# Thirty transposes of the identity ahead of TensorE's first convolution matmul

## The chip, the core and the metric

The kernel runs on one core of a Trainium2 chip. The metric is the device time of one execution in microseconds (us). Before the change three runs took 349.12, 352.05 and 352.96 us: the median is 352.05 us.

## What the kernel must compute

Input x has 8 batches of 128 rows of 256 channels, and there is a context of the same shape. Two layers each add a mixer and a feed-forward part to x, both scaled by the tanh of a gate:

```
x = x + tanh(g_xattn[0]) * gated_long_convolution(ctx, ctx, layernorm(x), ssm_kernel, D)
x = x + tanh(g_ffn[0])   * mixture_64_experts_top6(layernorm(x), ...)      # capacity 128
x = x + tanh(g_xattn[1]) * wkv_recurrence(time_decay, time_first, layernorm(x), ctx)
x = x + tanh(g_ffn[1])   * mixture_8_experts_top2(layernorm(x), ...)
```

The convolution of the first line takes, for each head, the outer product k (x) v of 8 by 8 channels at each position, convolves it along the positions with the head's taps, adds D times itself, and multiplies with the normalised x, summed over 8 channels:

```
kv  = einsum('bhil,bhjl->bijhl', k_, v_)
out = causal_conv(kv, ssm_kernel) + kv * D
out = einsum('bijhl,bhil->bjhl', out, q_)
```

## The kernel before, in words

Every engine has its own program, written out by hand, and the engines meet at semaphores. 128 rows lie on the 128 partitions.

**The opening.** SyncE starts the loads: the padded taps, the first half of x (xs), the first taps' windows (tz, a Toeplitz block of 128 by 256 for each head), the context (cr), the small vectors (small, which hold D), the rest of these, and then 6.4 MB of weights in eight parts (w_raw). GpSimd (POOL) makes the constants (ident, tri, anti, ones; lines 496 to 507). VectorE (DVE) takes the layer-norm statistics of x, then adds D to the taps' windows (patch, line 1096) and makes one of the outer products (line 388). POOL makes the other outer products z (line 388). ScalarE (ACT) normalises x into qn (its rows are named oc, line 697), TensorE (PE) transposes qn (q_turn, through turn, line 837), and ACT copies the transposes to qt (line 684).

**The convolution.** It has 32 units conv(k), in the order of k. An even unit is two matmuls (line 874), an odd one is four (lines 876 and 877), each of 128 by 128 by 256 in float32. The trace shows two rows for each of these matmuls and one for a transpose. DVE multiplies each unit's result with qt (line 1121) and sums it (line 1128). TensorE issues conv(0) and conv(1), the four transposes q_turn(0) to q_turn(3), conv(2) to conv(5), q_turn(4) to q_turn(7), and conv(6) to conv(17). Then the first half's result is turned (o_turn) and added to x, and the remaining units are spread over the first expert groups. conv(k) waits for its z (z_pool or z_dve), for its taps (patched or toep_in), and from k = 4 on for the DVE product of three units before (prod_ok), whose bank it takes.

**The experts.** Then TensorE works through the expert groups: up (line 968) and down (line 1001), each as three matmuls of split halves (w_hi, w_lo, hT_hi, hT_lo). The low halves of the first layer's weights, w_lo, come by eight accumulating transfers that POOL starts in its program order (line 526). The gates of the tokens go out to memory (gate_rows) and come back spread over the partitions (G), where POOL or DVE multiplies them in (POOL: av, line 558).

The first lines of TensorE's program read:

```
pe.wait_ge(const_ok, 5)          # POOL's constants are there
def q_turn(b): ...
for k in range(HALF + 2):
    if k in Q_TURN: ...four q_turn...
    conv(k)
```

Of the kernel before, what the change touches and what calls it, by code (L numbers as in the profile page):

```python
# [12 lines left out]
P = 128  # L13
# [12 lines left out]
Z_DVE = ((0, 1),)  # L26
PATCHED = 2
Q_TURN = (2, 6)
SPARE = 412


# [158 lines left out]
def build(nc, small_d, x, ctx_t, ctx_rev, conv_pad, w0, w1, taps_d, gate_d, out):  # L190
    es = ExitStack()
    with es:
        def sb(name, shape, dt=F32, stack=es):
            return stack.enter_context(nc.sbuf_tensor(name, shape, dt))

        def pb(name, shape):
            return es.enter_context(nc.psum_tensor(name, shape, F32))
# [16 lines left out]
        ident = sb("ident", [P, P])  # L214
# [66 lines left out]
        mask = sb("mask", [P, TB, E1])  # L281
        sb("spare", [P, SPARE])
        sil = sb("sil", [P, 2, 2, TOK])
# [23 lines left out]
        M1 = pb("M1", [P, 512])  # L307
# [527 lines left out]
        def _(pe):  # L835
            def turn(dst, src):
                return pe.transpose(dst, src, ident[:])  # L837

            pe.wait_ge(const_ok, 5)

            def q_turn(b):
                s, i = divmod(b, HB)
                pe.wait_ge(qn_ok, b + 1)
                if s == 1:
                    pe.wait_ge(qT_ok, i + 1)
                for t in range(NT):
                    mm = turn(M[i][:, t * P:(t + 1) * P], qn[s][:, i, t * P:(t + 1) * P])
                mm.then_inc(qT_ps, 1)

            def conv(k):  # L850
                v, t = divmod(k, NT)
                hp = v % HPAIRS
                if v < PATCHED:
                    pe.wait_ge(patched, 2 * (v + 1))
                elif v < HPAIRS:
                    pe.wait_ge(toep_in[2 if hp < 4 else 3], 16)
                by_vector = z_by_vector(v, t)
                if (v, t) in Z_DVE:
                    pe.wait_ge(z_dve, by_vector)
                else:  # L860
                    pe.wait_ge(z_pool, k + 1 - by_vector)
                if HALF + 4 <= k < HALF + 6:
                    pe.wait_ge(qT_ok, B)
                elif k >= HALF + 6:
                    pe.wait_ge(prod_ok, k - 1)
                elif k >= 4:
                    pe.wait_ge(prod_ok, k - 3)
                for h in range(2):
                    def of(a):
                        return a.rearrange("p (b h c) -> p b h c", h=2, c=HD * HD)[:, :, h, :]  # L870

                    tap, bank = tz[:, 2 * hp + h], of(Y[bank_of(k)])
                    if t == 0:
                        mm = pe.matmul(bank, tap[:, 0:P], of(z[:, 0, v % ZR]), start=True, stop=True)  # L874
                    else:
                        pe.matmul(bank, tap[:, P:2 * P], of(z[:, 0, v % ZR]), start=True, stop=False)  # L876
                        mm = pe.matmul(bank, tap[:, 0:P], of(z[:, 1, v % ZR]), start=False, stop=True)  # L877
                mm.then_inc(conv_ps, 1)
# [11 lines left out]
            for k in range(HALF + 2):  # L890
                if k in Q_TURN:
                    for i in range(HB):
                        q_turn(HB * Q_TURN.index(k) + i)
                conv(k)
# [573 lines left out]
```

## Time and profile before

| what | value |
|---|---|
| median of three runs | 352.05 us |
| the profiled execution's own time | 350.21 us |
| its span, first to last instruction | 348.5 us |
| PE busy | 326.9 us, 94% of the span |
| DVE busy | 216.7 us, 62% |
| POOL busy | 207.6 us, 60% |
| ACT busy | 178.8 us, 51% |

The span is shorter than the execution's own time by 1.71 us, which lies around the instructions. The busy share of PE is that of modelled ends: rows of back-to-back matmuls overlap, so the distance between starts tells more than a row's length. PE means matmuls, PEld the loading of their stationary operand. A queue's name with a q (SPq, POOLq) is that engine's sequencer.

### The profile page before, as it was taken

The numbers are of one execution on the slowest core, as the hardware profiler recorded it, in microseconds if no ns is written. First come the engines' busy times: TensorE is split into PE (matmuls) and PEld (weight loads), VectorE is DVE, ScalarE is ACT, GpSimd is POOL, SyncE is SP. The second block draws the span as 40 slices with busy tenths as digits, with TensorE's granted clock in tenths as the row PEclk, the third lists the DMA queues.
The fourth block names the chain that finished last, engine by engine and source line by source line (L and its number), as shares of the span: only waits on it lengthen the run. The fifth ranks groups of instructions, "written<-read, shape, count | busy, mean of one in ns | idle before, by whom it ended". The sixth has DMA issues, their size and how long they took to land.

```text
span 348.5 us, 6957 instructions
## 1 busy us (share of the span) xinstructions
PE 326.9 (94%) x2596; PEld 317.6 (91%) x2596; DVE 216.7 (62%) x435; ACT 178.8 (51%) x284; POOL 207.6 (60%) x221
## 2 busy tenths in 40 slices
PE   0999999997899999999999999999899899999996
PEld 0788889986799999999999999999899899999996
DVE  3699999565432656987688664778268833522353
ACT  1569377351356249643676449563585325532222
POOL 3988689160985366927486667997585345323210
PEclk9999999999999999999999999999999999999999
DMA  7998999844532204220256652222021123031200
GB/s 206 377 415 281 192 184 191 172 133 156 202 116 68 62 0 99 64 60 32 65 155 182 194 163 55 62 63 51 27 61 32 54 56 84 23 93 40 52 30 32
DMA packets 26865, 39.95 MB, mean 115 GB/s; under 512 B 4112, under 2 KB 22480, under 8 KB 26832
## 3 DMA queue, kind: packets, MB, share of 16 engines
q1 hardware_dynamic: 25648, 32.93, 31.5%
q0 software_dynamic: 1152, 6.55, 9.9%
q8 instruction: 21, 0.34, 0.4%
q14 instruction: 12, 0.10, 0.1%
q10 hardware_dynamic: 32, 0.02, 0.0%
HBM read 38.12 MB, written 1.37 MB: 113 GB/s over the span
## 4 chain that ended last, share of the span: by engine, by line
PE 70%; DVE 9%; issue 8%; DMA 4%; POOL 4%; ACT 3%; SPq 1%; DVEq 0%; ACTq 0%; POOLq 0%
PE U L968 37%; PE DN L1001 22%; PE U L874 3%; PE U L876 2%; PE M L837 2%; PE U L877 2%; DMA gate_rows<-gts 2%; POOL av L558 2%; DVE oc L1128 2%; DMA small<-in_small 1%; PE M L921 1%; DVE prod L1121 1%; DVE bst L1149 1%; DVE sa L1282 1%; DVE sil L1234 1%
## 5 line engine op out<-in xcount | busy, mean ns | idle before, releaser
L968 PE MATMUL U<-xT_hi,w_hi 128*128 128x256 f32 x488 | 127.1, 283 | 0.0
L968 PE MATMUL U<-xT_hi,w_lo 128*128 128x256 f32 x488 | 125.2, 280 | 0.0
L567 POOL TENSOR_TENSOR hT_lo<-av,hT_hi 128x512 fp32r<-128x512 f32 x55 | 75.6, 1374 | 62.1 <-ACT hT_hi L782 62.0
L968 PE MATMUL U<-xT_lo,w_hi 128*128 128x256 f32 x488 | 96.7, 280 | 0.0
L968 PEld LDWEIGHTS U<-xT_hi,w_hi 128*128 128x128 f32 x488 | 92.0, 189 | 0.6
L968 PEld LDWEIGHTS U<-xT_hi,w_lo 128*128 128x128 f32 x488 | 92.1, 189 | 0.2
L968 PEld LDWEIGHTS U<-xT_lo,w_hi 128*128 128x128 f32 x488 | 74.3, 188 | 0.0
L782 ACT ACTIVATE hT_hi<-av 128x512 fp32r<-128x512 f32 x60 | 37.9, 632 | 61.6 <-PE DN L1001 59.5
L1234 DVE TENSOR_TENSOR sil<-G,U 128x512 f32<-128x512 f32 x44 | 30.1, 683 | 58.2 <-PE U L968 58.1
L1001 PE MATMUL DN<-w_hi,hT_hi 128*128 128x256 f32 (+1 forms) x248 | 64.0, 291 | 1.2 <-DVE xs L1249 1.2
L1001 PE MATMUL DN<-w_lo,hT_hi 128*128 128x256 f32 (+1 forms) x248 | 61.5, 281 | 0.0
L1001 PEld LDWEIGHTS DN<-w_hi,hT_hi 128*128 128x128 f32 (+1 forms) x248 | 46.8, 189 | 2.3 <-issue 2.0
L1001 PEld LDWEIGHTS DN<-w_lo,hT_hi 128*128 128x128 f32 (+1 forms) x248 | 46.7, 188 | 0.0
L1001 PE MATMUL DN<-w_hi,hT_lo 128*128 128x256 f32 (+1 forms) x248 | 39.7, 280 | 0.0
L588 POOL TENSOR_TENSOR w_lo<-w_raw,w_hi 128x512 fp32r<-128x512 f32 x21 | 29.1, 1386 | 16.1 <-ACT w_hi L795 16.0
L388 POOL TENSOR_TENSOR z<-cr 128x512 f32<-128x512 f32 x31 | 33.0, 1134 | 7.9 <-DMA cr<-in_ctx_rev 5.4
L763 ACT ACTIVATE U<-U 128x512 f32<-128x512 f32 x44 | 25.6, 581 | 20.7 <-PE U L968 20.6
L1237 DVE TENSOR_TENSOR av<-sil,U 128x512 f32<-128x512 f32 x44 | 30.2, 687 | 7.6 <-ACT U L763 3.4
L1001 PEld LDWEIGHTS DN<-w_hi,hT_lo 128*128 128x128 f32 (+1 forms) x248 | 33.9, 189 | 0.0
L1245 DVE TENSOR_TENSOR av<-sil,U 128x512 f32<-128x512 f32 x16 | 10.9, 682 | 24.5 <-PE U L968 14.7
L1128 DVE TENSOR_REDUCE oc<-prod 128x64 f32<-128x512 f32 x32 | 21.4, 675 | 0.0
L874 PE MATMUL U<-z,tz 128*128 128x256 f32 x40 | 11.3, 408 | 9.5 <-DVE tz L1096 9.5
(145 smaller groups left out, 471.4 us busy)
## 6 DMA issues: line engine op xcount, KB each, us to landing
G<-gate_rows SPq DMA_DIRECT2D x136, 64.0 KB, 2.1
w_raw<-in_w SPq DMA_DIRECT2D x8, 800.0 KB, 14.0
w_lo<-in_w POOLq DMA_DIRECT2D x8, 800.0 KB, 9.1
w_raw<-in_w SPq DMA_DIRECT2D x10, 512.0 KB, 4.3
G<-gate_rows SPq DMA_DIRECT2D x16, 128.0 KB, 3.2
xs<-in_x SPq DMA_DIRECT2D x2, 512.0 KB, 5.4
tz<-taps_with_d SPq DMA_DIRECT2D x1, 1024.0 KB, 9.1
ct<-in_ctx_t SPq DMA_DIRECT2D x4, 256.0 KB, 5.5
```

The lines of the kernel that those rows point to most:

```text
L388: engine.tensor_tensor(z[:, t, v % ZR].rearrange("p (g j i) -> p g j i", j=HD, i=HD), rows.unsqueeze(3).to_broadcast(whole), rows.unsqueez ...
L567: pool.tensor_tensor(hT_lo[:, q % 2], av[:, q % AVR], hT_hi[:, q % 2].bitcast(F32), ALU.subtract).then_inc(hT_lo_ok, 1)
L588: pool.tensor_tensor(lo, raw, hi.bitcast(F32), ALU.subtract).then_inc(s1_lo, 1)
L763: act.activation(gate, gate, ACT.Silu).then_inc(sil_ok, 1)
L782: act.activation(hT_hi[:, q % 2].rearrange("p j k -> p (j k)"), av[:, q % AVR].rearrange("p j k -> p (j k)"), ACT.Copy).then_inc(hT_hi_ok, 1)
L874: mm = pe.matmul(bank, tap[:, 0:P], of(z[:, 0, v % ZR]), start=True, stop=True)
L968: mm = pe.matmul(dst, w[:, col + t * step:col + t * step + P], xp[:, n % 2, t, :], start=(i == 0), stop=(i == len(parts) - 1))
L1001: mm = pe.matmul(DN[:, i, 0:C], h[0:rows, q % 2, j, i * P:(i + 1) * P], w[0:rows, at:at + C], start=(g == 0 and k == 0 and (j, w) == parts ...
L1128: dve.tensor_reduce(oc[s][:, t, :, hp * 2 * HD:(hp + 1) * 2 * HD], prod[:, k % PR].rearrange("p (b r i) -> p b r i", b=HB, i=HD), AX.X, AL ...
L1234: dve.tensor_tensor(t, G[:, i % GR].rearrange("p j k -> p (j k)"), value, ALU.mult).then_inc(t_ok, 1)
L1237: dve.tensor_tensor(to, t, gate, ALU.mult).then_inc(av_ok, 1)
L1245: dve.tensor_tensor(to, t, value, ALU.mult).then_inc(av_ok, 1)
```

## The change

A constant WARM = 30 is added, and right behind TensorE's first wait (for the constants that POOL makes) stand thirty transposes of the identity. Their results go to the four 128-column quarters of the accumulator bank M1 in turn, and nobody reads them: no semaphore is signalled by them and no other engine waits for them. M1 is written again by q_turn(1), on the same engine. No other instruction of any engine is changed or moved; the lines behind the new ones are numbered higher by one to three.

```diff
@@ -26,6 +26,7 @@
 Z_DVE = ((0, 1),)
 PATCHED = 2
 Q_TURN = (2, 6)
+WARM = 30
 SPARE = 412
 
@@ -837,6 +838,8 @@
                 return pe.transpose(dst, src, ident[:])
 
             pe.wait_ge(const_ok, 5)
+            for i in range(WARM):
+                turn(M1[:, i % 4 * P:(i % 4 + 1) * P], ident[:])
 
             def q_turn(b):
                 s, i = divmod(b, HB)
```

## Rows read from the trace of the kernel before

**Rows 1.** The page: PE's busy share, its granted clock in 40 slices, the chain.
```profile
PE 326.9 (94%) x2596; PEld 317.6 (91%) x2596; DVE 216.7 (62%) x435; ACT 178.8 (51%) x284; POOL 207.6 (60%) x221
...
PEclk9999999999999999999999999999999999999999
...
PE 70%; DVE 9%; issue 8%; DMA 4%; POOL 4%; ACT 3%; SPq 1%; DVEq 0%; ACTq 0%; POOLq 0%
```

**Rows 2.** PE's waits, whole span: line, releaser, us in total, times, longest.
```profile
PE U L874 <- DVE tz L1096: 9.5, 1, 9.5
PE DN L837 <- DVE oc L1128: 3.0, 1, 3.0
PE M L837 <- ACT xn L730: 1.8, 2, 1.3
...
PE DN L874 <- DVE prod L1121: 0.9, 1, 0.9
```

**Rows 3.** Chain of waits, 9 to 22 us: start, length, what, and rows (x).
```profile
9.54 2.05 PE U L874 x4
11.58 0.85 PE U L876 x2
...
14.14 0.51 PE U L877 x2
14.65 0.44 PE M L837 x4
...
15.53 0.87 PE U L874 x4
16.39 0.43 PE U L876 x2
```

**Rows 4.** Timeline, 0 to 22 us: start, length, engine, line, what.
```profile
2.04 0.28 POOL L507 TENSOR_SCALAR_AFFINE_SELECT anti<-anti 128x128 f32<-128x128 f32 x1
...
9.36 0.68 DVE L388 TENSOR_TENSOR z<-cr 128x512 f32<-128x512 f32 x1
...
10.13 2.07 ACT L697 ACTIVATE oc<-xs,nbq,rsq 128x256 f32<-128x256 f32 x4 [5.67 <-POOL nbq L533]
...
10.97 4.03 POOL L388 TENSOR_TENSOR z<-cr 128x512 f32<-128x512 f32 x4
...
15.98 2.08 ACT L697 ACTIVATE oc<-xs,nbq,rsq 128x256 f32<-128x256 f32 x4
...
16.23 1.29 DVE L1121 TENSOR_TENSOR prod<-U,qt 128x512 f32<-128x512 f32 x2 [2.13 <-ACT qt L684]
...
16.78 6.04 POOL L388 TENSOR_TENSOR z<-cr 128x512 f32<-128x512 f32 x6
```

**Rows 5.** PE's timeline, 75 to 93 us: the first transposes behind its longest later wait.
```profile
80.95 1.09 PE L837 MATMUL DN<-ident,oc 128*128 128x128 f32 x8 [2.96 <-DVE oc L1128]
```

**Rows 6.** All transposes onto M by ident: ns min/median/max, first and last start.
```profile
L837 PEld LDWEIGHTS M<-ident,oc x16: 138/141/142, 14.3 to 37.6; 128*128 128x128 f32 x16
L837 PE MATMUL M<-ident,oc x16: 272/272/273, 14.5 to 37.7; 128*128 128x128 f32 x16
```

**Rows 7.** DVE's timeline, 24 to 27 us.
```profile
24.21 0.69 DVE L1121 TENSOR_TENSOR prod<-U,qt 128x512 f32<-128x512 f32 x1 [0.15 <-PE U L877]
...
25.41 0.68 DVE L1121 TENSOR_TENSOR prod<-U,qt 128x512 f32<-128x512 f32 x1
```

**Rows 8.** DMA issues of the taps at 7.19 and 8.15 us: KB, us to landing.
```profile
tz<-taps_with_d SPq DMA_DIRECT2D x1, 512.0 KB, 5.8
...
tz<-taps_with_d SPq DMA_DIRECT2D x1, 1024.0 KB, 9.1
```

**Rows 9.** Chain of waits, 58 to 95 us.
```profile
61.87 6.77 DMA gate_rows<-gts
```

**Rows 10.** Timeline of POOL, 60 to 100 us, with its idle time in brackets.
```profile
72.05 1.27 POOL L558 TENSOR_TENSOR av<-av,G 128x512 f32<-128x512 f32 x1 [1.66 <-DMA G<-gate_rows]
...
86.74 1.29 POOL L567 TENSOR_TENSOR hT_lo<-av,hT_hi 128x512 fp32r<-128x512 f32 x1 [8.90 <-ACT hT_hi L782]
```

## The prediction

> **What bounds the kernel now.** I read the page first: TensorE is busy for 94% of the span, the next engine for 62%, and the chain of work that ended last runs over PE for 70% of it [rows 1]. Then PE's waits over the whole span: apart from 9.5 us at the very start its longest are 3.0 us in one piece, 1.8 in two and 0.9 in one [rows 2]. So from 9.54 us on TensorE is nearly always at work, and whatever it does sooner at the start can reach the end, if the engines that feed it move too. Third the chain of the opening [rows 3], which shows what this change is about. From 9.54 us the rows of 256 columns come at 0.85 us for two, that is 0.43 us each; from about 14.2 us on the same rows take 0.43 us for two, or 0.215 us each. The factor is two, the ratio of TensorE's two levels, 1.2 and 2.4 GHz. The page's clock row stands at 9 all along [rows 1], so the level is read here from the spacing and not from that row. Before the rise TensorE had done nothing until 9.54 us and then 4.6 us of matmuls without a gap.
>
> **The change, step by step.**
>
> *When the transposes run.* TensorE's first wait is for POOL's five constants, the last of which ends at 2.04 + 0.28 = 2.32 us [rows 4]. conv(0) starts at 9.54 us, released by DVE's patch of the taps [rows 2, 3]. That leaves 7.2 us in which TensorE does nothing. Four transposes take 0.44 us at the high level [rows 3], 0.11 each, so at the low one twice as much, 0.22. Thirty take 3.3 us at the high level and 6.6 us at the low one. All at the low level they end at 8.9 us, 0.6 us ahead of conv(0). If the rise comes after 4.6 us of them, as it did after 4.6 us of matmuls, 21 run low, 9 high, and they end at 2.3 + 4.6 + 1.0 = 7.9 us; then 1.6 us are idle. PE's wait of 3.0 us further on did not cost the high level: the eight transposes right behind it take 1.09 us, of which 0.27 is the last one's own length, so they stand 0.12 us apart at most [rows 5, 6]. So I take 1.6 us as too short to lose it. The transposes themselves therefore cost nothing: the wait for the taps covers them. Nobody waits for their results, and what is queued behind them on TensorE is conv(0), which can't start earlier anyway.
>
> *What the high level saves.* Low: conv(0) 2.05 us, then three pieces of 0.85 and one of 0.51, 5.11 us up to the first q_turn at 14.65 [rows 3]. High: conv(0) 0.87 us and four pieces of 0.43 [rows 3], 2.59 us. The difference is 2.52 us; I take off some 0.1 us for the filling of the array behind an idle time, which the 2.05 us hold too. TensorE is then 2.4 us early at q_turn(0): 12.2 instead of 14.65 us.
>
> *Does every feeder allow it?* Each is compared with PE's new time, its old start less 2.4. Behind 15.53 us an even and an odd unit together take 0.87 + 4 x 0.43 = 2.59 us and the second four q_turn another 0.87 [rows 3], which gives the old starts of conv(4), q_turn(4), conv(6), conv(8) and conv(10): 18.1, 20.7, 21.6, 24.2 and 26.8.
> - z(0,1) by DVE ends at 10.04 us [rows 4]; conv(1) needs it at about 10.5.
> - qn(0) to qn(3) by ACT end at 12.20 us [rows 4]; q_turn(3) comes at about 12.9. A margin of 0.7.
> - POOL's first four z end at about 12.0, 13.0, 14.0 and 15.0 us (4.03 us for four) [rows 4]; conv(2) to conv(5) start at about 13.1, 14.0, 15.7 and 16.6. Enough.
> - The taps for conv(4) land at 7.19 + 5.8 = 13.0 us, those for conv(8) at 8.15 + 9.1 = 17.3 [rows 8], ahead of 15.7 and 21.8.
> - qn(4) to qn(7) end at 18.06 us [rows 4] and won't end sooner, since POOL's scales release them; q_turn(4) comes at 18.3. This is the thinnest margin, 0.2 us, though q_turn(4) wants only the first of the four.
> - POOL's next six z run from 16.78 to 22.82 us [rows 4], one a microsecond; conv(6) at 19.2 wants the first at 17.8, conv(10) at 24.3 the fifth at 21.8.
> - DVE's first product waits for qt, that is for PE's transposes and ACT's copies (2.13 us idle, start 16.23) [rows 4]. ACT can start the copies at about 12.6 and DVE, free at 14.1 by then, gains 16.23 - 14.1 = 2.1 us. It then has a product and a sum each 1.2 us [rows 7], against 2.59 / 2 = 1.3 us for a unit on PE [rows 3], and at 24.21 us it was already waiting for PE [rows 7]. So the missing 0.3 us are made up in a few units, and DVE is 2.4 us early as well.
>
> *What is late next.* The one place that does not move with PE is the return of the gates: the write of gate_rows takes 6.77 us from 61.87 us [rows 9], behind the last accumulating weight transfers. Those are started by POOL in its order, which follows PE and moves too, but the DMA engines may not finish them 2.4 us sooner. If nothing there moved, POOL's first multiplication with G would still start at 72.05 us, and POOL afterwards is idle for 8.90 us up to 86.74 [rows 10]. That idle time covers a delay of 2.4 us: cost nothing, and if that cover were gone, at most 2.4 us, the whole gain.
>
> **The sum.** The profiled execution took 350.21 us. 350.21 + 0 (the transposes, covered) - 2.4 = 347.8 us. The median of the three runs is 352.05, 1.84 above the profiled one, so for a median I forecast 352.05 - 2.4 = 349.6 us, which is 0.7% less. The bounds of the step: nothing gained, and 2.52 gained.
>
> **A rule against it.** No row before 9.54 us shows what transposes alone do to the level; every other transpose of the trace has matmuls ahead of it, those at 14.65 us too, which run 0.11 us apart [rows 3]. The Trainium skill, "TensorE: Matmul & The Clock Gate", section on the PE-mode transpose, says that the full rate does not engage for transpose mode, since such work does not count as busy in the same way. By that the sum would be 350.21 + 0 - 0, no gain.
>
> **The rivals.**
> - *The forecast* (0.60): transposes raise the level as matmuls do; conv(0) starts at the high one. 349.6 us.
> - *Transposes do not count* (0.26): they run at 0.22 us each, end at 8.9 us, and conv(0) starts low as before and rises 4.6 us later. Time as before, 352.05. For it: in the trace only matmuls, which multiply, stand ahead of the rise. Against it: transposes use the same two instructions as matmuls, load the same stationary 128 columns in 141 ns and stream for 272 ns [rows 6].
> - *A part only* (0.09): the level rises in the middle of conv(1), or the early work is given back where qn(4) to qn(7) or the gates are late [rows 4, 9]. About half, 350.9 us.
> - *They overrun* (0.05), the one on the other side: it decides from 7.2 / 30 = 0.24 us a transpose, and the low level is estimated at 0.22. If a load and its matmul did not overlap, one would take 0.14 + 0.27 = 0.41 us [rows 6], thirty 12.4 us, and conv(0) would start at 14.7 instead of 9.54: at the high level it and conv(1) would end at 17.3 instead of 14.65, 2.7 us late, 354.7 us; if the level is low as well, 5.2 us late or more, 357 us. Against it: four transposes in a row take 0.44 us, not 1.64 [rows 3].
>
> **How the numbers follow.** The likeliest gives 349.6. The three runs before spread from 349.12 to 352.96, so a median of the changed kernel can lie 2 us to either side. The forecast's own range is 347.4 to 351.6. The whole one takes in the case without gain: 347.0 to 352.9; left out are the overrun and the ends of the spread. About 1% is what a measurement of this kernel can tell from no change. The expected 0.7% lies below that, so within 1% holds most of it, 0.78: the forecast with most of its chance, no gain and half a gain. Faster by over 1%, 0.17, comes from the forecast with a lucky median. Slower by over 1%, 0.05, from the overrun and an unlucky median of the second case.
>
> **What would show it.** In the changed profile: 30 rows of transposes from 2.3 us; whether their spacing falls from 0.22 to 0.11 us and when; their end before 9 us; conv(0) still at about 9.5 us, its rows at 0.215 us from the start; q_turn(0) at 12.2 us; DVE's first product at about 14.1 instead of 16.23; PE's later waits as long as before, each 2.4 us earlier. A spacing of 0.43 us in conv(0) would speak for the second case; a start of conv(0) after 10 us for the fourth; PE waits between 12 and 20 us that were not there for the third.

## The result and the profile after

The changed kernel takes 349.71 us, the median of 20 runs, against 351.26 us for 20 runs of the kernel before. The ratio is 0.9947, with a 95% interval of 0.9921 to 0.9973: 0.5% faster, by 0.3 to 0.8%. The profiled execution took 348.56 us with a span of 346.8; before it was 350.21 and 348.5.

The opening. From the timeline of the changed kernel: start, length, engine, line, what, and in brackets the idle time before it.

```profile
2.38 5.27 PE L838 MATMUL M<-ident 128*128 128x128 f32 x30 [2.38 <-POOL anti L508]
...
8.92 0.60 DVE L1099 SCALAR_TENSOR_TENSOR tz<-anti,small,tz 128x128 f32<-128x128 f32 x2
```

And from its chain of waits (start, length, what, rows):

```profile
9.57 1.13 PE U L877 x4
10.71 0.43 PE U L879 x2
...
12.00 0.43 PE U L880 x2
12.43 0.44 PE M L838 x4
```

The thirty transposes run from 2.38 to 7.65 us, inside the idle time. DVE's patch of the taps starts at 8.92 us (8.83 before), and conv(0) at 9.57 instead of 9.54 us. Behind its first row, conv(0) and the whole of conv(1) have the spacing of the high level, 0.43 us for two, where [rows 3] has 0.85. The first q_turn comes at 12.43 us instead of 14.65: 2.22 us gained. (On the timeline, which goes by starts, it is 12.27 against 14.49 us.)

The end has only 1.7 us of these. In this pair of traces the loss can be placed. These are PE's longest waits in the changed kernel (line, releaser, us in total, times, longest):

```profile
PE DN L838 <- DVE oc L1131: 3.5, 1, 3.5
PE M L838 <- POOL anti L508: 2.4, 1, 2.4
PE U L877 <- DVE tz L1099: 1.9, 1, 1.9
```

All others are as in [rows 2]; the first has grown from 3.0 to 3.5 us. It is the wait in front of o_turn(2), which starts at 79.32 us, while [rows 5] has 80.95: 1.63 us sooner. DVE releases it. On the way there DVE has two short operations on the routing scores. This is DVE's timeline before, and POOL's:

```profile
72.86 0.54 DVE L1172 TENSOR_SCALAR sc<-es 128x128 f32<-128x128 f32 x1 [0.46 <-ACT es L740]
...
76.61 1.30 DVE L1199 TENSOR_SCALAR maskb<-left 128x128 bf16<-128x128 f32 x1
```

```profile
75.29 2.54 POOL L558 TENSOR_TENSOR av<-av,G 128x512 f32<-128x512 f32 x2
```

And these are the same of the changed kernel, DVE and then POOL:

```profile
70.81 0.98 DVE L1175 TENSOR_SCALAR sc<-es 128x128 f32<-128x128 f32 x1 [0.46 <-ACT es L741]
...
75.00 1.30 DVE L1202 TENSOR_SCALAR maskb<-left 128x128 bf16<-128x128 f32 x1
```

```profile
70.44 1.26 POOL L559 TENSOR_TENSOR av<-av,G 128x512 f32<-128x512 f32 x1 [2.19 <-DMA G<-gate_rows]
...
73.68 2.53 POOL L559 TENSOR_TENSOR av<-av,G 128x512 f32<-128x512 f32 x2
```

Read the ends. POOL's first multiplication with the gates ends at 73.32 us before [rows 10] and 71.70 after; DVE's sc ends at 73.40 and 71.79. POOL's next two end at 77.83 and 76.21; DVE's maskb ends at 77.91 and 76.30. Each time DVE ends 0.08 or 0.09 us behind POOL, however early it began. So DVE starts sc 2.05 us sooner and ends it 1.61 us sooner. The 1.61 us come from the gates: their write starts 2.23 us sooner but takes longer, as the chain of the changed kernel shows beside the 6.77 us of [rows 9]. Whether it takes longer because of the change, one pair of traces cannot tell; the experiments come back to it.

```profile
59.64 7.39 DMA gate_rows<-gts
```

### The profile page after: what moved, and what is told of

Read it like the earlier page. It is cut to its first block, busy times and chain, and to the rows that moved or that the text cites. A ratio compares the mean times of both kernels' runs of the same rounds, so it can differ in the third digit from the quotient of the medians.

```text
span 346.8 us, 7017 instructions
## 1 busy us (share of the span) xinstructions
PE 329.9 (95%) x2626; PEld 321.0 (93%) x2626; DVE 217.1 (63%) x435; ACT 178.9 (52%) x284; POOL 207.5 (60%) x221
## 4 chain that ended last, share of the span: by engine, by line
PE 70%; DVE 9%; issue 8%; DMA 4%; POOL 4%; ACT 3%; SPq 1%; DVEq 0%; ACTq 0%; POOLq 0%
PE U L971 37%; PE DN L1004 22%; PE M L838 2%; PE U L877 2%; PE U L880 2%; PE U L879 2%; DMA gate_rows<-gts 2%; POOL av L559 2%; DVE oc L1131 2%; DMA small<-in_small 1%; PE M L924 1%; DVE prod L1124 1%; DVE bst L1152 1%; DVE sa L1285 1%; DVE sil L1237 1%
## 5 line engine op out<-in xcount | busy, mean ns | idle before, releaser
L771 ACT ACTIVATE sil<-U 128x512 f32<-128x512 f32 x16 | 9.5, 594 | 17.4 <-PE U L971 17.1
```

The lines of the kernel that those rows point to most:

```text
L771: act.activation(sil[:, q % 2].rearrange("p j k -> p (j k)"), gate, ACT.Silu).then_inc(sil_ok, 1)
```

## The experiments

Theory A: the transposes raise TensorE's level; 2.2 us are gained in the opening; about 0.6 us of it are lost because the gates come back only 1.6 us sooner and DVE has to let POOL's multiplications pass. The rival (theory B) puts either the rise or the loss elsewhere. "o_turn(2)" below is where TensorE stands after DVE's release; the rest of the program is the same from there in all kernels.

**Thirty matmuls in place of the transposes.**

```diff
-                turn(M1[:, i % 4 * P:(i % 4 + 1) * P], ident[:])
+                pe.matmul(M1[:, i % 4 * P:(i % 4 + 1) * P], ident[:], ident[:], start=True, stop=True)
```

> The thirty transposes are replaced by thirty ordinary matmuls of the identity with itself, 128 by 128 by 128 in float32. Theory A (transposes raise TensorE's clock as matmuls do): the same opening, conv(0) at about 9.6 us with its first units' rows 0.215 us apart, q_turn(0) at 12.4 us, end as after the change. Theory B (it is not the transposes, or not they alone, that raised it): matmuls show another rise or another spacing in conv(0). A matmul of float32 has two rows for one of a transpose, so thirty may end later than 9.6 us: two rows of 0.21 us at the low level and 0.11 at the high one give 2.4 + 3.3 + 22 x 0.22 = 10.5 us, and then conv(0) starts about 1 us late.

Measured, one run: 348.98 us, span 347.2. PE's timeline:

```profile
2.38 9.11 PE L842 MATMUL M<-ident 128*128 128x128 f32 x60 [2.38 <-POOL anti L508]
11.33 1.03 PE L877 MATMUL U<-z,tz 128*128 128x256 f32 x4
```

The sixty rows overrun the taps, conv(0) starts 1.8 us late and not 1 us as expected, and runs at the high level: matmuls raise it too. The end hardly shows it: o_turn(2) starts at 79.63 us, 0.31 us behind the changed kernel, though the first q_turn is 1.65 us behind (13.92 against 12.27 us on the timeline). DVE shows why:

```profile
72.39 0.77 DVE L1175 TENSOR_SCALAR sc<-es 128x128 f32<-128x128 f32 x1 [0.46 <-ACT es L741]
76.37 0.23 DVE L1202 TENSOR_SCALAR maskb<-left 128x128 bf16<-128x128 f32 x1
```

maskb takes 0.23 us here. It falls into a gap between two of POOL's multiplications, which end at 76.33 and start again at 77.00 us. A later start paid off by luck of phase.

**Fifteen transposes.**

```diff
-WARM = 30
+WARM = 15
```

> Fifteen transposes in place of thirty. They end at about 2.4 + 15 x 0.165 = 4.9 us, before the 5.6 us at which the spacing fell in the changed kernel, and 4.7 us of idle time follow. Theory A (the clock rises after a stretch of work and falls back in idle time): conv(0) at the low spacing, q_turn(0) near 14.6 us, end as before the change. Theory B (any work in the opening is enough): conv(0) at the high spacing, q_turn(0) at 12.4 us.

Measured, one run: 351.35 us, span 349.6. The table by stage (from:to, us, PE busy, granted clock, DMA share, GB/s) reads:

```profile
8.00:9.00 1.00, 0.00 (x0) 1.00 1.06 327
9.00:10.00 1.00, 0.89 (x4) 0.91 1.07 344
10.00:11.00 1.00, 1.00 (x4) 0.50 1.10 351
11.00:12.00 1.00, 1.00 (x3) 0.50 1.08 352
12.00:13.00 1.00, 1.00 (x4) 0.50 0.96 338
13.00:14.00 1.00, 1.00 (x8) 0.89 1.04 370
```

Theory A in the main, but not its time: the first q_turn comes at 13.49 us on the timeline and not near 14.6, since conv(0) did not start low. The transposes end at 5.84 us and 3.3 us of idle time follow. conv(0) begins at the high level, then the record falls to 0.50 and stays there for 3.3 us. The rows are 0.43 us apart there. This shows two things: fifteen transposes alone had raised the level (else there would be nothing to fall), and the idle time lost it again. In the trace of the changed kernel, where 1.9 us were idle, it held. The end was expected as before the change and came 1.1 us later (span 349.6 against 348.5): the level fell a second time at 81 us, of which more below. The two falls make this run's mean granted clock 0.990.

**Eighty transposes.** WARM = 80.

> Eighty transposes, to price the overrun. Twenty at the low level until 5.6 us and sixty 0.11 us apart end at 12.2 us, 2.6 us after the taps are ready. conv(0) starts at 12.2 us at the high level, q_turn(0) at about 14.8 us, 0.15 us later than in the kernel before, and the end is within 0.5 us of that of the kernel before. If the clock did not matter for the end, it would be 2.6 us later than before the change.

Measured, one run: 352.74 us, span 351.0.

```profile
2.38 11.50 PE L838 MATMUL M<-ident 128*128 128x128 f32 x80 [2.38 <-POOL anti L508]
13.72 1.03 PE L877 MATMUL U<-z,tz 128*128 128x256 f32 x4
```

My expectation of 12.2 us for conv(0) was wrong by 1.5: it took 0.165 us for a transpose at the low level, which is a mixture of both. The low spacing is 0.21 us, near the 0.22 that the prediction had estimated. (Eighty at 0.108 us would take 8.6 us; from the first start to the last it took 11.2, so some 25 stood at the low level.) conv(0) starts 4.15 us late against the changed kernel, o_turn(2) at 81.98 us, 2.66 us behind it, as DVE's maskb again slips past POOL (0.24 us). The end was expected within 0.5 us of that of the kernel before and came 2.5 us behind it; 1.4 us of that are a fall of the level behind o_turn(2), of which more below. The overrun is paid for, less what the phase gives back.

**The gates sooner, in both kernels.** POOL issues the last accumulating weight transfer behind its first multiplication with the gates.

```diff
-LOW0_AT = {1: (5,), 2: (6,), 3: (7,)}
+LOW0_AT = {1: (5,), 2: (6,), 5: (7,)}
```

In the changed kernel:

> The changed kernel with the last accumulating weight transfer issued by POOL behind its first multiplication with the gates, so that the write of gate_rows is not queued behind it. Theory A (0.6 us of the gain is lost because the gates' way through the DMA queues is not 2.2 us but 1.6 us earlier, and DVE has to let POOL's multiplications with the gates pass): gate_rows lands 2 to 4 us sooner, POOL's av multiplications end sooner, DVE's mask operation (1.30 us) shortens to some 0.25, and the transposes o_turn(2), at 79.3 us in the changed kernel, come 0.6 to 1.7 us sooner; the end likewise, 345.2 to 346.2 us of span. Theory B (the 0.6 us are lost on TensorE's own way or elsewhere): the gates land sooner, but o_turn(2) stays at 79.3 us and the span at 346.8.

Measured: 349.01 us, ratio to the kernel before 0.9905, 0.9873 to 0.9937. DVE's two operations, and POOL's multiplications:

```profile
70.43 0.23 DVE L1175 TENSOR_SCALAR sc<-es 128x128 f32<-128x128 f32 x1 [0.46 <-ACT es L741]
...
73.87 0.99 DVE L1202 TENSOR_SCALAR maskb<-left 128x128 bf16<-128x128 f32 x1
```

```profile
67.90 1.29 POOL L559 TENSOR_TENSOR av<-av,G 128x512 f32<-128x512 f32 x1
...
72.23 2.54 POOL L559 TENSOR_TENSOR av<-av,G 128x512 f32<-128x512 f32 x2
```

The gates' way back is shorter: their first read from memory starts at 64.3 instead of 67.1 us. sc takes 0.23 us instead of 0.98, since POOL's first multiplication is over. maskb still ends 0.09 us behind POOL's next two (74.86 and 74.77), and so does not shorten to 0.25 as I had written. o_turn(2) starts at 77.89 us, 1.43 us sooner, as theory A has it; 0.22 us of that are an earlier opening (first q_turn at 12.05 instead of 12.27 us). But the span is 347.0, not 345.2 to 346.2. The stages behind o_turn(2) tell why (from:to, us, then PE, PEld, DVE, ACT and POOL busy, granted clock, DMA share, GB/s):

```profile
78.00:79.00 1.00, 1.00 (x10) 1.00 (x11) 0.84 (x2) 0.00 (x0) 0.00 (x0) 0.95 0.74 156
79.00:80.00 1.00, 1.00 (x6) 1.00 (x6) 1.00 (x2) 0.00 (x0) 0.00 (x0) 0.50 0.11 27
80.00:81.00 1.00, 1.00 (x7) 1.00 (x6) 0.00 (x0) 0.00 (x0) 0.00 (x0) 0.50 0.00 0
81.00:82.00 1.00, 1.00 (x7) 1.00 (x7) 0.00 (x0) 0.45 (x1) 0.00 (x0) 0.50 0.91 143
82.00:83.00 1.00, 1.00 (x9) 1.00 (x9) 0.00 (x0) 0.15 (x1) 0.00 (x0) 0.84 0.98 385
```

Behind an idle time of 2.34 us TensorE falls to half rate for about 3.4 us. Two of the seven runs of this kernel have a mean granted clock of 1.000 and spans of 345.9 and 345.4 us, as expected; the other five stand at 0.995.

In the kernel before:

> The kernel before with the last accumulating weight transfer issued later, without any transposes of the identity. Theory A (the opening gives 2.2 us, of which 0.6 were lost on the gates' way): o_turn(2) starts 2.1 to 2.3 us later here than in the changed kernel with the same move (77.9 us), that is at about 80.1 us, and not 1.6 us later as between the two kernels without the move. Theory B (0.6 us are lost in another place): 79.5 us.

Measured, one run: 349.59 us, span 347.7.

```profile
80.11 1.10 PE L837 MATMUL DN<-ident,oc 128*128 128x128 f32 x8 [2.33 <-DVE oc L1128]
```

80.11 less 77.89 is 2.22 us, the full gain of the opening in this pair too (first q_turn at 14.27 and 12.05 us), where the two profiled kernels without the move differ by 1.63. With the gates out of the way nothing is lost between the opening and o_turn(2). So the 0.6 us lay on the gates' way. It does not show that the change causes this loss in every execution, and the next pair of traces speaks against that.

**The wait in front of o_turn(2) filled.** A run's record gives TensorE's mean granted clock: 1.000, 0.995 or 0.990. The changed kernel's 20 runs are six at 1.000 (mean 347.2 us), eleven at 0.995 (349.7) and three at 0.990 (351.0). Of 29 runs of the kernel before that were recorded beside the experiments, three stand at 1.000 and 26 at 0.995, none at 0.990. Half a per cent of 348 us is 1.7 us, or 3.5 us at half rate. If the fall seen above is the reason, filling the wait should remove it.

```diff
                 if q == TURNED_AT:
+                    for i in range(24):
+                        turn(TURN[:, i % 4 * P:(i % 4 + 1) * P], ident[:])
                     o_turn(2)
```

In the changed kernel, and then in the kernel before:

> The changed kernel, and in front of o_turn(2), where TensorE waits 3.5 us for DVE, 24 more transposes of the identity into the free bank M0. In earlier runs of one kernel the times fall into groups about 1.7 to 2.5 us apart that go with the recorded mean clock, 1.000, 0.995 and 0.990; the profile of a run at 0.995 shows the clock at 0.50 for some 3.4 us right behind that wait. Theory A (the idle time in front of o_turn(2) lets the clock fall in most runs, which costs 1.7 us): with the wait filled, the clock in the records is 1.000 in nearly all runs and the median falls from 349.7 to 347.5 us or less. Theory B (the clock falls for another reason, or transposes do not hold it): the same three groups, median 349.7.

> The kernel before, with 24 transposes in front of o_turn(2) alone. Theory A (the fall behind that wait is a cost of its own, whatever the opening does): records at 1.000 in nearly all runs, median 350.0 us, 2 us under the 352.0 of the kernel before. The opening shows conv(0) at the low spacing. Theory B: no change, 352 us, most records at 0.995.

Measured: the changed kernel with it takes 348.49 us, ratio 0.9923 (0.9907 to 0.9940); the kernel before with it 350.10 us, ratio 0.9962 (0.9946 to 0.9977). Every one of their records is 1.000 or 0.999, where 16 of the 17 runs of the kernel before beside them stand at 0.995. (A sixth run of the changed kernel took 1879.44 us, and no trace shows why; the figures above leave it out.) PE's timeline of the changed kernel with it:

```profile
75.22 2.78 PE L838 MATMUL M<-ident 128*128 128x128 f32 x24
78.70 1.10 PE L838 MATMUL DN<-ident,oc 128*128 128x128 f32 x8 [0.69 <-DVE oc L1133]
```

The cause is as theory A says, which the kernel before shows best, as it was run with and without the filling side by side; the changed kernel without it was not among these runs. The sizes are not as expected: the kernel before gained 1.3 us and not 2, the changed one came to 348.5 and not 347.5 us. I had taken the distance between the groups of runs for the price of a fall; the traces below put it at 1.4 to 1.5 us.

These two traces are also a second pair of the kernels with and without the opening transposes, with the gates' transfer where it was. The first q_turn and o_turn(2) from PE's timeline and the gates' write from the chain, for the kernel before with the wait filled, and then the first q_turn and the write for the changed one (its o_turn(2) stands above):

```profile
13.65 0.60 PE L837 MATMUL M<-ident,oc 128*128 128x128 f32 x4
...
61.03 7.29 DMA gate_rows<-gts
...
80.69 1.09 PE L837 MATMUL DN<-ident,oc 128*128 128x128 f32 x8 [0.84 <-DVE oc L1130]
```

```profile
11.79 0.60 PE L838 MATMUL M<-ident,oc 128*128 128x128 f32 x4
...
59.17 7.25 DMA gate_rows<-gts
```

The opening gains 1.86 us here, since in this trace of the kernel before the level rose 3.5 us after conv(0) had started, and not 4.6. At o_turn(2) the gain is 1.99 us (80.69 less 78.70): nothing is lost. The write of the gates takes about the same time in both. In all traces with the transfer in its old place it takes 6.77 and 7.29 us in the kernel before, and 7.39, 6.97, 7.07 and 7.25 us in the changed one. So the 0.6 us of the first pair lies within what this write differs by between executions, and how much the change loses there on average is not shown.

**All three together.** 36 transposes in the opening, the later transfer, and 18 transposes in front of o_turn(2).

> Three things together: 36 transposes in the opening (so that the idle time behind them is under 1.2 us), the last accumulating weight transfer issued behind POOL's first multiplication with the gates, and 18 transposes in front of o_turn(2), where the wait is 2.3 us by then. Theory A (each removes a cost of its own): all records at 1.000, median between 345.8 and 347.5 us, a ratio to the kernel before of 0.982 to 0.987. Theory B (they overlap, or the clock falls elsewhere): 348.5 us or more.

Measured: 347.29 us, ratio 0.9893 (0.9878 to 0.9908), all records 1.000 or 0.999, span 345.5.

```profile
2.38 6.41 PE L838 MATMUL M<-ident 128*128 128x128 f32 x36 [2.38 <-POOL anti L508]
8.97 1.13 PE L877 MATMUL U<-z,tz 128*128 128x256 f32 x4 [0.18 <-DVE tz L1101]
...
77.94 1.09 PE L838 MATMUL DN<-ident,oc 128*128 128x128 f32 x8 [0.36 <-DVE oc L1133]
```

The time lies in the band of theory A, the ratio does not reach it. It is 1.1% faster than the kernel before and beats both kernels.

**Twenty-two transposes.** WARM = 22.

> Twenty-two transposes, which end at 6.5 to 7.1 us and leave 2.3 to 2.8 us of idle time ahead of conv(0). Theory A (an idle time of that length can cost the level again, as the 3.5 us behind fifteen did): conv(0) or conv(1) falls to rows 0.43 us apart, q_turn(0) near 13.5 to 14.6 us, a record of 0.990. Theory B (22 are as good as 30): q_turn(0) at 12.0 to 12.4 us and o_turn(2) at 78.7 to 79.4 us.

Measured, one run: 348.02 us, span 346.3. Theory A for the opening: 2.65 us of idle time, conv(0) and half of conv(1) at the low spacing, first q_turn at 13.39 us on the timeline. The record is 0.995 and not 0.990, as the level held behind o_turn(2). But o_turn(2) starts at 78.77 us, sooner than in the changed kernel. DVE and POOL:

```profile
71.76 0.23 DVE L1175 TENSOR_SCALAR sc<-es 128x128 f32<-128x128 f32 x1 [0.46 <-ACT es L741]
75.20 0.54 DVE L1202 TENSOR_SCALAR maskb<-left 128x128 bf16<-128x128 f32 x1
```

```profile
72.36 1.27 POOL L559 TENSOR_TENSOR av<-av,G 128x512 f32<-128x512 f32 x1 [3.07 <-DMA G<-gate_rows]
...
74.37 1.29 POOL L568 TENSOR_TENSOR hT_lo<-av,hT_hi 128x512 fp32r<-128x512 f32 x1 [0.74 <-ACT hT_hi L783]
75.61 2.52 POOL L559 TENSOR_TENSOR av<-av,G 128x512 f32<-128x512 f32 x2
```

Here the gates' write took 8.04 us and they came so late that DVE started ahead of POOL's multiplications both times; maskb waited only for the end of hT_lo (75.74 and 75.66 us). Being 0.95 us late at sc, DVE was still 0.55 us early at o_turn(2). Gates much sooner or somewhat later are both better than gates at the same time.

**The changed kernel twice more.**

> The changed kernel once more, for a second trace of it. Its twenty runs lay between 346.3 and 351.2 us. Theory A (the spread comes from the clock's fall behind the wait in front of o_turn(2)): from o_turn(2) to the end it takes 267.5 us where the record is 1.000 and 268.9 to 269.1 where it is 0.995. Theory B: another stretch differs.

> The changed kernel once more, for a third trace, with the same two expectations: 267.5 us from o_turn(2) to the end with a record of 1.000 and 268.9 to 269.1 us with 0.995, or another stretch that differs. A run near 346.5 us would show whether o_turn(2) comes 2 us sooner in it or the rest is shorter.

Measured: 349.49 and 349.68 us, both with a record of 0.995. The first one's stages around the end of its wait of 3.14 us (PE busy, granted clock, DMA share, GB/s):

```profile
78.00:80.00 2.00, 1.16 (x8) 0.84 0.26 84
80.00:82.00 2.00, 2.00 (x11) 0.50 0.04 8
82.00:84.00 2.00, 2.00 (x16) 0.81 0.84 219
```

All traces together, sorted by whether the level fell behind o_turn(2):

| kernel | o_turn(2) starts | span | from there to the end | the level fell there |
|---|---|---|---|---|
| before | 80.95 | 348.5 | 267.6 | no |
| changed | 79.32 | 346.8 | 267.5 | no |
| 30 matmuls | 79.63 | 347.2 | 267.6 | no |
| 22 transposes | 78.77 | 346.3 | 267.5 | no |
| before, gates sooner | 80.11 | 347.7 | 267.6 | no |
| before, wait filled | 80.69 | 348.1 | 267.4 | no |
| changed, wait filled | 78.70 | 346.3 | 267.6 | no |
| all three | 77.94 | 345.5 | 267.6 | no |
| 15 transposes | 80.68 | 349.6 | 268.9 | yes |
| 80 transposes | 81.98 | 351.0 | 269.0 | yes |
| changed, gates sooner | 77.89 | 347.0 | 269.1 | yes |
| changed, second trace | 78.84 | 347.8 | 269.0 | yes |
| changed, third trace | 78.90 | 347.9 | 269.0 | yes |

Two terms give the span of every trace: when o_turn(2) starts, and 267.5 us, to which a fall adds 1.4 to 1.5 us. The runs near 346.5 us were not caught in a trace. By the two terms their o_turn(2) would lie at about 77.3 us, which DVE could reach if both its operations slipped past POOL, but that is worked out and not seen.

## Why the prediction was right, and where not

- **Forecast and range.** 349.6 us were forecast and 349.71 measured, inside the range. That the two figures agree to 0.1 us is luck in good part: a gain of 2.4 us was forecast, and the profiled executions differ by 1.65 us (347.8 forecast, 348.56 measured), the medians by 1.55. The median of before was 351.26 us over 20 runs, 0.8 us lower than over three, which made up for it.
- **The transposes cost nothing.** Right. They end at 7.65 us (7.9 forecast), 0.21 us apart at first and 0.11 later. In four more traces of thirty they end at 8.20 to 8.75 us, still ahead of conv(0).
- **The transposes raise the level.** Right, and it was the step with the most doubt. The Trainium skill, "TensorE: Matmul & The Clock Gate", section on the PE-mode transpose, says the full rate does not engage for them. These traces do not agree: with 15 transposes and nothing else on TensorE, conv(0) begins at the high level, and with 30 all of it runs there in all five traces. It may not do so in every execution: three of the changed kernel's 20 records are 0.990, as that of the run with 15, one of whose two falls was in the opening. No trace shows such a run of the changed kernel, so this stays a guess.
- **The size in the opening.** 2.4 us forecast, 2.22 measured in the profiled pair, 1.86 in the second, where the kernel before rose sooner. The missing 0.2 of the first pair are the first unit, which takes 1.13 us behind an idle time and not 0.87 and a tenth, and 0.03 us of a later start.
- **The feeders.** Right in the profiled execution: PE has no new wait between 9.57 and 40 us. The thin margin at q_turn(4) held. DVE's first product starts at 14.01 us (14.1 forecast). In the third trace of the changed kernel conv(1) waits 0.17 us for DVE's z, a feeder for which the prediction had 0.5 us to spare.
- **What is late next.** This is the step that failed. It named the right place, the gates behind the weight transfers, and priced it at nothing, since POOL is idle for 8.90 us afterwards [rows 10]. That cover is real for POOL. But POOL's multiplications hold up DVE's sc and maskb while they run, DVE releases o_turn(2), and so the gates' delay reached TensorE: 0.6 us in the profiled pair, nothing in the second pair. That the gates' way reaches TensorE is shown by moving the transfer; how large the loss is on average stays open. The clue stood in the trace of before: the same operation takes 0.23 us at 52.81 us, where POOL is idle, and 1.30 at 76.61, where it ends with POOL.

```profile
52.81 0.23 DVE L1199 TENSOR_SCALAR maskb<-left 128x128 bf16<-128x128 f32 x1
```

- **A wait of 3.0 us does not cost the high level.** True of the profiled execution from which it was read, but not of most runs: 26 of 29 records of the kernel before are 0.995, one fall each, and filling the wait in front of o_turn(2) took the falls away. A fall there costs 1.4 to 1.5 us. Both kernels pay it, so it did not spoil the difference much. It may have helped a little: the changed kernel has 6 of 20 records at 1.000. Why its level falls there less often, with a wait that is no shorter, stays open.
- **The overrun rival.** Loads and transposes overlap: 0.21 us apart at the low level, below the deciding 0.24. With 80 transposes the overrun could be seen at work.

## What to carry to other kernels

Idle time of TensorE ahead of its first real work can be filled with transposes of a constant at no cost, as long as they end before that work could start, and what they save is the time that the first work would have spent at half rate; they must come close enough to that work that the level holds. The same holds for a wait of two or three microseconds in the middle of a kernel, which one profiled execution may show as harmless. And when a stage is moved, cost its idle neighbours by whom they hold up while they run, not only by whether they have time to spare.

## What the runs showed of the hardware

- The level rose after some 3.2 to 6 us of back-to-back transposes, worked out from the time of the whole at 0.213 us each before and 0.109 behind. It was a different time in each trace: thirty took 5.27, 5.84, 6.37, 6.05 and 5.82 us in five traces of the same opening. Fifteen took 3.46 us, all at the low spacing, and the level was high 3.26 us later. Without opening transposes it was 4.6 us of matmuls in two traces and 3.5 in a third.
- The idle times behind which it fell were 2.07, 2.34, 2.65, 3.14 (twice), 3.26 and 3.69 us; those behind which it held were 1.89, 1.93, 2.21, 2.33, 2.96 and 3.48 us. So idle times from 2.07 to 3.48 us did either, and one execution does not tell what the next will do.
- The granted clock stood at 1.00 in the stages of the opening while rows were at twice their spacing (transposes 0.213 us apart with 15 of them, 2.4 to 5.8 us); the falls behind a rise stood at 0.50. The spacing of rows is the safer reading at a kernel's start.
- DVE's operations sc and maskb, from SBUF to SBUF, took 0.23 us alone and up to 1.31 us beside a POOL tensor_tensor, ending 0.08 or 0.09 us behind it; between two POOL operations they could slip in.
